# A mixture-of-experts tile list made in two parts, with the expert loop written out

### What is the reference?

```python
x = x + L0_attn(layernorm(x)); x = x + L0_ffn(layernorm(x))      # causal attention; top-2 of 8 experts
x = x + L1_attn(layernorm(x))                                    # linear attention, no softmax
logits = x_flat @ w_gate + b_gate                                # x_flat = layernorm(x)
route_p, route_idx = max(softmax(logits)), argmax(softmax(logits))
h = relu(x_flat @ W1[e] + b1[e])                                 # 128 -> 512, for every expert e
y = h @ W2[e] + b2[e]                                            # 512 -> 128
x = x + y[route_idx, arange(n)] * route_p[:, None]
```

### What was edited?

The list of the second experts is made in two parts. Part one, 16 full tiles, is made in `bridge` from the counts after 24 token tiles, in three pieces set between the last groups' routing; part two, 24 tiles, is made inside the expert stage on VectorE, in iterations 0 and 1. `bridge` issues 20 scatters, the expert stage the other 12. The gathers of part one wait for 24 scatters, those of part two for all, for the tails and for the list. All eight tails are stored from SyncE's queue behind the fourth gather. The 20 iterations are written out for every engine. (The functions that made the first layer's list already take a part's number and now also the table of parts; a semaphore of the attention is merged into another.)

```diff
+SECOND = ((0, 8), (8, 20))
+EARLY_TILES, SENT = 24, 20
-def tables(nc, dve, t, slots, b, link, counted):
...
-def store_tails(eng, t, counted, first, w):
...
-def count_tiles(nc, t, link, p):
+def count_tiles(nc, t, link, phases, p):
...
-def experts(nc, t, slots, w, ys):
+def second_experts(nc, t, out):
...
-        def run(eng, body):
-
-            for i in range(4):
-                body(i, i)
-            with eng.Fori(1, NI // 4 - 1) as i:
-                for r in range(4):
-                    body(i * 4 + r, r)
-            for i in range(NI - 4, NI + 2):
-                body(i, i % 4)
...
+            for j in range(SENT, NT):
+                scatter_choice(nc, t, j)
+            for i in range(NI):
+                give(i)
...
         @block.sync
         def _(sp):
+            def load(i):
+                if i == SECOND[0][0]:
+                    sp.wait_ge(t["scattered1"], 16 * EARLY_TILES)
+                if i == SECOND[1][0]:
+                    sp.wait_ge(t["scattered_d"], 16 * (NT - EARLY_TILES))
+                    sp.wait_ge(t["tails_stored"], 16 * E * 2)
+                    sp.wait_ge(t["tabled"], len(PHASES) + 2)
+                rows = [sp.value_load(tidx[0:1, 1, i * 2 + s:i * 2 + s + 1], min_val=0, max_val=E * REGION - RT) for s in range(2)]
+                if i >= 4:
+                    sp.wait_ge(xT_done, i - 3)
+                    sp.wait_ge(y_ready, i - 3)
                 for s in range(2):
+                    sp.dma_start(xt[i % 4][:, s, :], queue[bass.ds(rows[s], RT), :]).then_inc(xt_loaded[i % 4], 16)
+
+            def store_tail(e):
+                row = sp.value_load(t["tails"][0:1, e:e + 1], min_val=0, max_val=E * REGION - RT)
+                sp.dma_start(queue[bass.ds(row, RT), :], t["nothing"][:, 0:W]).then_inc(t["tails_stored"], 16)
+
+            for i in range(NI):
+                load(i)
+                if i == 3:
+                    for e in range(E):
+                        store_tail(e)
...
         @block.vector
...
+            dve.wait_ge(t["packs_loaded"], 64)
+            copy_w(0)
+            copy_w(1)
+            for i in range(NI + 2):
+                if i >= 2:
+                    take_y(i - 2)
+                if 0 <= i - 1 < NI:
+                    take_go(i - 1)
+                if i + 2 < NI:
+                    copy_w(i + 2)
+                if i == 0:
+                    count_tiles(nc, t, link, SECOND, 1)
+                    find_experts(nc, t, link, SECOND, 1)
+                if i == 1:
+                    find_rows(nc, dve, t, link, SECOND, 1, len(PHASES))
...
+def scatter_choice(nc, t, j):
+
+    nc.gpsimd.indirect_dma_start(out=t["queue1"], out_offset=bass.IndirectOffsetOnAxis(ap=t["rseats"][:, 0, j:j + 1], axis=0),
+                                 in_=t["rxr"][:, j, :, :].rearrange("p k a -> p (k a)"),
+                                 in_offset=None).then_inc(t["scattered1" if j < EARLY_TILES else "scattered_d"], 16)
...
 def bridge(nc, t, dram, ys):
...
-            for j in range(NT):
+            for j in range(SENT):
                 scatter(j)
...
-            store_tails(act, t, counted, E // 2, 1)
...
-            tables(nc, dve, t, 1, bufs, link, counted)
+                if i == NSEQ:
+                    count_tiles(nc, t, link, SECOND, 0)
+                if i == NSEQ + 1:
+                    find_experts(nc, t, link, SECOND, 0)
+                if i == NSEQ + 2:
+                    find_rows(nc, dve, t, link, SECOND, 0, len(PHASES))
+            link(nc.vector.tensor_copy(t["tails"][:], filled[:]))
```

More of the change, by code:

```diff
@@ L361, in prologue @@
                 project_v(0, 0, 0, 2)
-                pe.wait_ge(mask_ready, 1)
+                pe.wait_ge(ident_ready, 3)
                 for k in range(NU):
@@ L833, in body @@
                 if b == NSEQ - 1:
-                    count_tiles(nc, t, link, 0)
-                    find_experts(nc, t, link, 0)
-                    find_rows(nc, dve, t, link, 0)
+                    count_tiles(nc, t, link, PHASES, 0)
+                    find_experts(nc, t, link, PHASES, 0)
+                    find_rows(nc, dve, t, link, PHASES, 0, 0)
                 if at == "D":
@@ L885, in prologue @@
                 nc.gpsimd.affine_select(out=t["mask_qk"][:], in_=t["mask_qk"][:], compare_op=ALU.is_ge, fill=MASKED,
-                                        base=0, pattern=[[0, 4], [-1, P]], channel_multiplier=1).then_inc(mask_ready, 1)
+                                        base=0, pattern=[[0, 4], [-1, P]], channel_multiplier=1).then_inc(ident_ready, 1)
                 for c in range(LEAD):
@@ L1048, in count_tiles @@
     region, thr = cst[:, o:o + E], cst[:, E:E + NTHR]
-    if p < len(PHASES) - 1:
+    if p < len(phases) - 1:
         link(nc.vector.scalar_tensor_tensor(out=ends[:], in0=filled[:], scalar=float(1 - RT), in1=region, op0=ALU.add, op1=ALU.subtract))
@@ L1058, in count_tiles, with find_experts @@
     link(nc.vector.tensor_tensor_scan(ends[:], t["tri"][:, P:P + E], tl[:], 0.0, ALU.mult, ALU.add))
-def find_experts(nc, t, link, p):
+def find_experts(nc, t, link, phases, p):
     _, tl, ends, past, here, ef, first, _, _, _, taken, _ = t["tables"]
-    i, j = PHASES[p]
+    i, j = phases[p]
     n, cst = 2 * (j - i), t["cst"]
@@ L1074, in find_experts @@
     link(nc.vector.reduce_sum(ef[:, 0:n], past[:, 0:n, :], axis=AX.X))
-    if p == len(PHASES) - 1:
+    if p == len(phases) - 1:
         link(nc.vector.tensor_scalar(ef[:, 0:n], ef[:, 0:n], float(E - 1), None, ALU.min))
@@ L1082, in find_experts, with find_rows @@
         link(nc.vector.tensor_tensor(past[:, 0:n, :], here[:, 0:n, :], taken[:].unsqueeze(1).to_broadcast([P, n, E]), ALU.mult))
-def find_rows(nc, dve, t, link, p):
+def find_rows(nc, dve, t, link, phases, p, tabled):
     _, _, ends, past, here, ef, first, row, left, padf, taken, upto = t["tables"]
-    i, j = PHASES[p]
+    i, j = phases[p]
     n, cst, tidx = 2 * (j - i), t["cst"], t["tidx"]
@@ L1114, in find_rows @@
     nc.vector.tensor_copy(tidx[:, 1, 2 * i:2 * j], row).then_inc(t["tabled"], 1)
-    dve.wait_ge(t["tabled"], p + 1)
+    dve.wait_ge(t["tabled"], tabled + p + 1)
 def first_experts(nc, t, dram, ys):
@@ L1326, in _ @@
                 if i == 1:
-                    count_tiles(nc, t, link, 1)
+                    count_tiles(nc, t, link, PHASES, 1)
                 if i == 2:
-                    find_experts(nc, t, link, 1)
+                    find_experts(nc, t, link, PHASES, 1)
                 if i == 3:
-                    find_rows(nc, dve, t, link, 1)
+                    find_rows(nc, dve, t, link, PHASES, 1, 0)
                 if i == 4:
@@ L1338, in _ @@
                 if i == 8:
-                    count_tiles(nc, t, link, 2)
+                    count_tiles(nc, t, link, PHASES, 2)
                 if i == 9:
-                    find_experts(nc, t, link, 2)
+                    find_experts(nc, t, link, PHASES, 2)
                 if i == 11:
-                    find_rows(nc, dve, t, link, 2)
+                    find_rows(nc, dve, t, link, PHASES, 2, 0)
                 if i == 13:
@@ L1465, in _ @@
                     rank()
-def experts(nc, t, slots, w, ys):
-    W = (w + 1) * (D + 1)
-    NI, pads, tidx, queue = n_tiles(slots) // 2, t["pads"], t["tidx"], t[f"queue{w}"]
-    ident, wpack = t["ident"], t[f"wpack{w}"]
+def second_experts(nc, t, out):
+    W, NI = 2 * (D + 1), n_tiles(1) // 2
+    pads, tidx, queue, ident, wpack = t["pads"], t["tidx"], t["queue1"], t["ident"], t["wpack1"]
     with ExitStack() as ctx:
         def sb(name, shape, n=2, dt=F32):
-            return [ctx.enter_context(nc.sbuf_tensor(f"{name}{i}_{w}", shape, dt)) for i in range(n)]
+            return [ctx.enter_context(nc.sbuf_tensor(f"{name}{i}_1", shape, dt)) for i in range(n)]
         def ps(name, shape):
-            return ctx.enter_context(nc.psum_tensor(f"{name}_{w}", shape, F32))
+            return ctx.enter_context(nc.psum_tensor(f"{name}_1", shape, F32))
         def sem(name):
             return ctx.enter_context(nc.semaphore(name))
-        xt, xT, hT, yt = sb("xt", [P, 2, W], 4), sb("xT", [P, 2 * RT]), sb("hT", [P, 2, FC, RT]), t["yt"]
+        xt, xT, hT, yt = sb("xt", [P, 2, W], 4), sb("xT", [P, 2 * RT]), sb("hT", [P, 2, FC, RT]), sb("yt", [P, 2, D])
         wb = sb("wb", [P, 2, PK + D], 4)
@@ L1509, in has @@
[L1509 to L1515, removed]
+        y_stored = t["y_stored1"]
+        xT_done, xT_ready, w_ready, go_ready, biased = sem("xT_done"), sem("xT_ready"), sem("w_ready"), sem("go_ready"), sem("biased")
+        h_done, hT_ready, y_done, y_ready, step = sem("h_done"), sem("hT_ready"), sem("y_done"), sem("y_ready"), sem("step")
+        block = ctx.enter_context(nc.Block(no_gpsimd_drain=True))
@@ L1517, in _, with loads @@
+        def loads(i):
+            return (i // 4 + 1) * 32
         @block.gpsimd
         def _(pool):
[L1519 to L1525, removed]
-                for s in range(2):
```

(184 more changed lines are left out.)

21 lines of the change are left out of this document (2 added, 19 removed).

### What did one profiled run look like?

How to read it: one execution, slowest core, us unless ns; L and a number is a source line. 1 busy time by engine, 2 the same in 40 slices (tenths; PEclk the granted TensorE clock), 3 DMA queues, 4 the chain that set the end, 5 groups by cost and what they waited for, 6 DMA issues and landing times. The chain is left out here.

```text
span 675.0 us, 15373 instructions
## 1 busy us (share of the span) xinstructions
PE 534.8 (79%) x4931; PEld 439.7 (65%) x4931; DVE 450.7 (67%) x1287; ACT 354.4 (53%) x894; POOL 341.0 (51%) x459
## 2 busy tenths in 40 slices
PE   2259899999899989976699999999357571399996
PEld 1126666676567666644699989999246461398986
DVE  4545777977998798654676855553279878355662
ACT  2004545754555565453465766766257774265653
POOL 1202443333367536565754777776352447144555
PEclk9655999999999999897799999999657885699999
DMA  6643444444445444326322332221491114322330
GB/s 168 121 90 72 93 111 110 97 96 99 96 107 126 119 97 117 71 68 257 84 66 69 96 93 82 82 75 57 115 355 63 63 64 151 101 80 84 94 101 21
DMA packets 59525, 69.37 MB, mean 103 GB/s; under 512 B 9241, under 2 KB 50657, under 8 KB 57148
## 3 DMA queue, kind: packets, MB, share of 16 engines
q1 hardware_dynamic: 51168, 52.48, 30.7%
q0 software_dynamic: 7168, 14.77, 6.6%
q10 hardware_dynamic: 1116, 1.22, 0.9%
HBM read 45.31 MB, written 23.67 MB: 102 GB/s over the span
## 5 line engine op out<-in xcount | busy, mean ns | idle before, releaser
L616 DVE TENSOR_REDUCE mx<-max_ps 128x2 f32<-128x512 f32 (+1 forms) x192 | 128.5, 688 | 58.3 <-PE max_ps L277 56.2
L457 ACT ACTIVATE pT<-sc_ps 128x1536 f32<-128x1536 f32 x64 | 92.9, 1452 | 78.9 <-PE sc_ps L305 78.4
L1184 POOL DMA_INDIRECT expert_rows<-yt,go x72 | 78.4, 1089 | 30.0 <-issue 19.3
L1362 ACT ACTIVATE hT<-h_ps,wb 128x128 f32<-128x128 f32 x288 | 78.5, 386 | 20.2 <-PE h_ps L1409 19.4
L858 POOL TENSOR_TENSOR turn<-eps 128x1 f32<-128x1 f32 x64 | 12.7, 199 | 148.4 <-ACT pT L457 148.3
L274 PE MATMUL max_ps<-mask_qk,identb 128*128 128x256 bf16 (+1 forms) x192 | 63.4, 330 | 21.2 <-DMA wpack<-parts_scratch 16.6
L58 POOL DMA_INDIRECT expert_queues<-rxr,rseats x64 | 64.7, 1011 | 26.7 <-issue 17.4
L1250 DVE COPY wb<-wpack 128x1156 f32 x72 | 53.8, 789 | 34.2 <-issue 26.8
L1409 PE MATMUL h_ps<-xT,wb 128*128 128x128 f32 x576 | 72.0, 279 | 0.5 <-ACT xT L1353 0.5
L1527 POOL DMA_INDIRECT out_x<-yt,go x40 | 44.1, 1103 | 52.4 <-DVE go L1573 43.9
L1419 PE MATMUL y_ps<-wb,hT 128*128 128x128 f32 x576 | 70.0, 275 | 0.0
(11 more groups left out here) (307 smaller groups left out, 1115.2 us busy)
## 6 DMA issues: line engine op xcount, KB each, us to landing
wpack<-in_wpack SPq DMA_DIRECT2D x2, 4112.0 KB, 15.5
parts_scratch<-parts SPq DMA_DIRECT2D x16, 384.0 KB, 3.0
xt<-expert_queues SPq DMA_DIRECT2D x40, 129.0 KB, 2.1
xt<-expert_queues SPq DMA_DIRECT2D x72, 64.5 KB, 2.0
wpack<-parts_scratch SPq DMA_DIRECT2D x24, 192.0 KB
kst<-parts_scratch SPq DMA_DIRECT2D x24, 192.0 KB
qst<-parts_scratch SPq DMA_DIRECT2D x72, 64.0 KB
wpack<-parts_scratch SPq DMA_DIRECT2D x63, 64.0 KB
```

Of the source, the lines that this page charges most:

```text
L457: nc.scalar.activation(pT[u][:], sc_ps[:].rearrange("p a s -> p (a s)"), ACT.Exp, scale=float(DH) ** -0.5).then_inc(probs_ready, 1)
L616: nc.vector.reduce_max(mx[:, s, h0:h0 + n], max_ps[:, (k + 1) % 2, :].rearrange("p (h k) -> p h k", h=n), axis=AX.X).then_inc(unit_reduced, 1)
L1184: nc.gpsimd.indirect_dma_start(out=ys, out_offset=bass.IndirectOffsetOnAxis(ap=go[i % RING][:, s:s + 1].bitcast(mybir.dt.uint32), axis=0), ...
L1362: last = nc.scalar.activation(hT[i % 2][:, s, c, :], h_ps[i % 2][:, s, c * RT:(c + 1) * RT], ACT.Relu, bias=wb[i % 4][:, s, FF + c:FF + c ...
```

### What were the times without the change?

| | us |
|---|---|
| median of 3 runs | 678.66 (674.54 to 679.0) |
| the profiled execution's own time | 676.95 |
| its span | 675.0 |
| mean granted TensorE clock | 0.892 of full |
| TensorE matmuls busy | 534.8 (79%) |
| VectorE / ScalarE / GpSimd busy | 450.7 / 354.4 / 341.0 |

### Faster or slower?

Slower: a run takes 0.98% more time than it did.

The changed kernel takes 682.42 us (median of 13 runs, 678.5 to 684.5), the kernel before 675.63 us beside it (13 runs, 672.2 to 679.0): a ratio of 1.0098, 95% interval 1.0076 to 1.0120. It is slower by 6.8 us.

The account below looks back on a forecast made before the run. It took the middle stage's end and the second expert stage's start to decide, with TensorE pacing from there; 0 (start) + 1 (stores) - 2 (loop) gave about 1 us less, 677.5 us, range 671 to 682.5.

Parts of the forecast that it names:

- within 1%: Whole kernel: the changed time lies within 1% of the kernel before; chance 0.75, against 0.16 faster and 0.09 slower.
- The tail stores make gather 4 about 1 us late: SyncE's queue, expert stage: eight stores between gathers 3 and 4 take 8.4 us, where four took 4.2; about 1 us lost.
- The head start is spent on the barrier, net 0: Middle stage's end: scatters 20 to 23 follow VectorE's end, the fourth landing at 578.3 like the old last; 0, ±1 us.
- the forecast's 571.2: Middle stage: VectorE's forecast end, 566.8 plus 4 us of first-part arithmetic and 0.4; GpSimd restarts near 571.7.
- The written-out loop gives back 2 us: Expert stage: dropping register arithmetic and branches returns half of TensorE's 3.1 us idle in 57, some 2 us over the stage.
- The second part's list fits while VectorE waits: Expert stage: the 24-tile part, some 7 us of VectorE, fits while VectorE waits for the first product.
- The strongest way to the other side: Barrier opens at 574, not 571.5, and the tail stores' delay is not made up: costs 5 us, ends near 683 us.

### Why was the prediction wrong?

It forecast 677.5 us, about 1 us less than before; the kernel became 6.8 us slower (682.42 against 675.63 us, ratio 1.0098, 1.0076 to 1.0120). The main cause is one term of its sum: the eight tail stores on SyncE's queue between the fourth gather and the fifth, which is gather 4, as they are counted from 0. The sum was 0 for the start, 1 for the stores and -2 for the written-out loop; the runs showed 0 for the start, about 7 for the stores with what follows from them, and 0 for the loop. That the measured time lies inside the stated range, 671 to 682.5 us, is luck: the forecast was counted from the median of three runs, 678.66 us, 3 us above that of 13. Likewise "within 1%", with a chance of 0.75, holds only at its edge, on the side opposite to the forecast, and the interval reaches beyond it.

- **The tail stores make gather 4 about 1 us late: the step that failed, in its size.** Their length was forecast well (8.4 us; 8.6 measured), their effect not. The prediction gave no working for the 1 us, and the queue's whole calendar does not allow it: four gathers take 8.4 us of issue before the stores begin, so the queue is busy from 577.6 to 595.7 and gather 4 goes at 597.2, 4.9 us after the finished rows that free its buffer (592.3). In the kernel before, the queue waited 4.6 us for these rows; the stores needed twice that. Counted from the same scatter in the middle stage, the fifth transpose comes 6.1 us later than before, 5.0 of them behind the fourth. With the stores issued from idle ScalarE's queue, and nothing else changed, the kernel took 675.99 us, ratio 1.0000 (0.9976 to 1.0023): as far as the interval tells, 1.6 us either way, the whole 0.98% is theirs. (The one trace of it has the 20th transpose 1.9 us behind that of before; 0.8 us of this is there at the first transpose.) With two stores behind each of four gathers on the same queue it took 677.49 us, ratio 1.0028 (1.0000 to 1.0057); there gather 4 was issued 0.2 us behind its rows, and more than half of what stayed in the trace was that it took 3.6 us to land, whose cause is open.
- **What a dry TensorE costs behind the wait: left out.** The wait of 5.1 us was followed by a mean granted clock of 0.62 over 6 us and a hidden product of 3.62 us instead of 1.95. A wait of 1.9 us at pair 6 came on top; its gather took 3.8 us to land, the next one that TensorE waited for 2.2, and no run shows why. With 24 scatters ahead of the barrier the wait at pair 4 was as long (5.2 us), the clock behind it as low (0.60), and pair 6 waited only 0.3 us. From the fifth transpose to the 20th the changed kernel needed 66.3 us and the kernel before 63.1. With the stores spread, this stretch was 63.2 us again. (The trace is of the slowest of the 13 executions, so these waits are its own and not those of the median.)
- **The head start is spent on the barrier, net 0: right.** The last scatter that the first gathers wait for was issued 19.3 us after the 17th of the 32 scatters, as before, and the first transpose came 26.8 us after the 17th instead of 26.7. VectorE ended 13.8 us after the 17th scatter, where the forecast's 571.2 made it 15.0. The mechanism was shown by issuing 24 scatters ahead of the barrier instead of 20: the first transpose came 7.7 us earlier and the kernel took 673.41 us, ratio 0.9945 (0.9913 to 0.9976), faster than before even with the misplaced stores.
- **The written-out loop gives back 2 us: wrong.** With the loop written out, and nothing else, the kernel before took 676.34 us, ratio 1.0000 (0.9975 to 1.0024). The idle time that the prediction meant to halve, 3.1 us in 57, was not TensorE's own register arithmetic: seven waits for gathers at a transpose (0.22 to 0.70 us each) make up 3.1 us of it, and those hang on finished rows and on a transfer of 2 us.
- **The second part's list fits while VectorE waits: right for this kernel, with little to spare.** It took 7.2 us of VectorE (7 forecast), and here VectorE was idle for 4.3 us before it took the first product. Where the start was 7.5 us earlier (24 scatters ahead, stores spread), the list ended 1.3 us behind that product and stood in its way.
- **The strongest way to the other side** named a late barrier and stores not made up, together 5 us and a time near 683 us. The time came out there, but by half of that story: the barrier opened on time, and the stores' delay, larger than forecast, was not made up.

### What carries over to other kernels?

A DMA queue issues in the order of its engine's program and so has a calendar of its own (here a gather whose buffer was free at 592.3 went at 597.2, behind eight stores). Before work is moved onto it, add up everything that it issues from its last free moment to the next transfer that something waits for, address loads included (here 1.1 us for each store of one tile, 2.1 us for a gather of two tiles), and compare the end with the moment at which that transfer could go. Stores that are needed only later belong on the queue of an engine that is idle then. And what an early start waits for must all be issued ahead of the barrier: four scatters behind it cost this kernel 7.7 us at the first transpose.

### What did the runs show of the hardware?

- A wait of 5.1 us at pair 4 left TensorE at a mean granted clock of 0.62 for the next 6 us (hidden product 3.62 us against 1.95); a wait of 5.2 us at the same place in another kernel left it at 0.60, a wait of 1.8 us in a third at 1.00.
- A store of 129 KB takes 1.0 to 1.1 us of a queue's time to issue, with its row number read from SBUF into a register, on SyncE (8.6 us for eight) as on ScalarE (8.2 us for eight).
- A hardware loop of four bodies over five engines and its written-out form ran alike to within a quarter of a per cent (ratio 1.0000, 0.9975 to 1.0024).
